# Moving the gated sum into x of the mixing stage from VectorE to GpSimd, between the row scatters

**Trace summary.** One profiled execution on the slowest core, in us unless ns is written; L12 is line 12 of the kernel. 1 busy time (PEld: TensorE's weight loads), 2 busy tenths in 40 slices (PEclk: granted clock), 3 DMA queues, 4 the chain that ended last, 5 costly groups with the idle time before them and its releaser, 6 DMA issues. The chain is left out here.

```text
span 2173.4 us, 43722 instructions
## 1 busy us (share of the span) xinstructions
PE 1657.8 (76%) x13719; PEld 1287.7 (59%) x13719; DVE 1572.9 (72%) x4219; ACT 1336.7 (62%) x3202; POOL 1133.5 (52%) x1241
## 2 busy tenths in 40 slices
PE   6588888888756649489975777777776742999995
PEld 5466767667624434246653555555556541999994
DVE  7689898898838854278977999999654542555555
ACT  4577787787817972168754888888354331655551
POOL 3267777777600017623325888888525454444440
PEclk8699999999956659789987999999865555999998
DMA  3000000000041113331100000000311112222216
GB/s 111 17 2 2 2 2 2 2 2 2 2 189 37 37 35 45 49 119 59 49 1 0 1 1 1 1 1 1 158 34 36 33 40 59 69 66 65 64 55 240
DMA packets 84930, 92.00 MB, mean 42 GB/s; under 512 B 11696, under 2 KB 69040, under 8 KB 84000
## 3 DMA queue, kind: packets, MB, share of 16 engines
q1 hardware_dynamic: 67840, 62.77, 9.1%
q0 software_dynamic: 14560, 22.24, 3.9%
q10 hardware_dynamic: 2304, 4.20, 0.5%
HBM read 46.25 MB, written 42.91 MB: 41 GB/s over the span
## 5 line engine op out<-in xcount | busy, mean ns | idle before, releaser
L2289 POOL TENSOR_TENSOR delta_A<-delta_A,delta_sW 128x256 f32<-128x256 f32 x256 | 194.1, 758 | 78.1 <-ACT delta_sW L2136 50.7
L2059 PE MATMUL delta_u<-delta_m,tables_sb 128*128 128x256 f32 x512 | 166.4, 407 | 81.3 <-DVE delta_m L2209 81.3
L2909 POOL DMA_INDIRECT choice_rows<-ffn_y,ffn_xg x135 | 129.2, 957 | 171.0 <-DVE ffn_y L3016 166.2
L586 PE MATMUL attn_out<-attn_turned,attn_v_diag 64*64 64x256 f32 (+7 forms) x4096 | 164.3, 317 | 35.6 <-DVE attn_turned L746 35.2
L586 PEld LDWEIGHTS attn_out<-attn_turned,attn_v_diag 64*64 64x64 f32 x4096 | 146.9, 150 | 63.4 <-issue 47.1
L650 ACT ACTIVATE attn_p_geo<-attn_kp_wide,attn_geo_cols 128x32 f32<-128x32 f32 (+6 forms) x448 | 179.9, 508 | 0.0
L663 ACT ACTIVATE attn_p_att<-attn_score,attn_mx 128x32 f32<-128x32 f32 (+7 forms) x512 | 149.3, 392 | 48.6 <-DVE attn_mx L734 48.6
L2136 ACT ACTIVATE delta_sW<-delta_W,tables_sb 128x256 f32<-128x256 f32 x256 | 126.6, 506 | 78.8 <-DVE delta_W L2231 74.8
L2059 PEld LDWEIGHTS delta_u<-delta_m,tables_sb 128*128 128x128 f32 x512 | 87.2, 190 | 131.7 <-DVE delta_m L2209 124.9
L2055 PE MATMUL delta_u<-delta_v_own,tables_sb 128*128 128x256 f32 x512 | 153.6, 382 | 8.7 <-DVE xnT L2196 8.7
L2866 POOL DMA_INDIRECT rows<-mix_rows,mix_slot x128 | 123.9, 968 | 54.6 <-issue 50.3
(11 more groups left out here) (398 smaller groups left out, 4788.2 us busy)
## 6 DMA issues: line engine op xcount, KB each, us to landing
ffn_xg<-rows SPq DMA_DIRECT2D x135, 66.0 KB
acc<-route_zero SPq DMA_DIRECT2D x10, 832.0 KB
comb_rows<-choice_rows SPq DMA_DIRECT2D x32, 256.0 KB
rows<-route_rows SPq DMA_DIRECT2D x8, 640.0 KB, 3.4
load_rows<-in_x SPq DMA_DIRECT2D x16, 256.0 KB, 4.7
bT<-acc SPq DMA_DIRECT2D x16, 256.0 KB, 4.1
qT<-acc SPq DMA_DIRECT2D x16, 256.0 KB, 4.4
x_kept<-xT SPq DMA_DIRECT2D x16, 256.0 KB, 3.4
```

Of the source, the lines that this page charges most:

```text
L586: last = nc.tensor.matmul(O[HALF * gr:HALF * gr + HALF, pair, kind * T + SLOT * n:kind * T + T], v_diag[rows, gr, n], turned[rows, kind, g ...
L2059: nc.tensor.matmul(corrections(h, pp % 2), g.t("same_head"), m1[:, h].rearrange("p t d b -> p (t d b)"), start=False, stop=True).then_inc( ...
L2289: nc.gpsimd.tensor_tensor(A[:, t % 8], A[:, (t - 1) % 8], sW[:, t % RING], ALU.add).then_inc(k.A, 1)
L2909: nc.gpsimd.indirect_dma_start(g.choice_rows, bass.IndirectOffsetOnAxis(xg[:, n % RING, D:D + 1].bitcast(U32), 0), y[:, n % RING, :], None ...
```

**Old kernel.**

| | before |
|---|---|
| time, median of 3 runs | 2172.45 us (2170.69 to 2174.25) |
| the profiled execution: own time, span | 2175.19 us, 2173.4 us |
| mean granted TensorE clock | 0.856 of full speed |
| busy over the span: PE, PEld, DVE, ACT, POOL | 76%, 59%, 72%, 62%, 52% |
| the mixing stage, first GpSimd instruction to last scatter issued | 1552.6 to 1828.1 us |
| busy in 1698 to 1730 us (one round and a little): PE, DVE, ACT, POOL | 22.4, 16.3, 11.5, 16.0 us of 32 |
| granted clock in that stretch | 0.62 |

**Task.**

```python
B, T, D = 32, 256, 128            # x is kept by channel as [128, B * T]
x  = x + gate1[b] * mixed         # attention output, per batch b
h4 = norm(x) * scale2[b] + shift2[b]
x  = x + gate2[b] * h4            # the sum that moves
# h4 also goes, normalized, to the router (top 2 of 8 experts) and to the expert rows
```

**Patch.** The four sums of a round, one VectorE instruction each, become four pairs on GpSimd: a product of h4 and the gate into a tile `gated`, and a sum of that into x, with a semaphore wait between the two and one between pairs. The pairs of round i + 1 are issued in `send(i)`, behind its scatters number 0, 1, 3 and 5; the pairs of round 0 stand ahead of the first `send`. `skipped` now counts batches, so ScalarE waits for twice the count.

```diff
--- before.py
+++ after.py
@@ -2318,6 +2318,7 @@
     LAST = NCH // PAR - 1
     PIECES = 4
     FLIGHT = 3
+    SKIPS = (0, 1, 3, 5)
     with Scope(nc, "mix") as s:
         w_out = s.sb("w_out", [128, D])
         router = s.sb("router", [128, E1])
@@ -2335,6 +2336,7 @@
         mixed = s.sb("mixed", [128, PAR, CH])
         unit = s.sb("unit", [128, PAR, TILES, D])
         h4 = s.sb("h4", [128, PAR, CH])
+        gated = s.sb("gated", [128, T])
         rows = s.sb("rows", [128, 2, PAR, TILES, K1, ROW1])
         ids = s.sb("ids", [128, N // 128, K1], U32)
         slot = s.sb("slot", [128, N // 128 * K1], U32)
@@ -2374,7 +2376,7 @@
         logits, counts = small[:, 0:SIDE * E1], small[:, SIDE * E1:(2 * SIDE + 1) * E1]
         c = s.sems("w_in w_ready x_first x_rest up_in up_scaled down_in consts picks region filled spare_in fills_in table ids_made"
                    " heads heads_read row_sums sums_read norm_v guess newton shift stats moments narrow narrow_out"
-                   " logits scored route mask placed counted owned ranked exp named slots")
+                   " logits scored route mask placed counted owned ranked exp named slots gated")
         k = [s.sems("sq0 wide on out_made mixed x_added by_token unit by_channel modulated sq2 turned rows_read skipped",
                     par) for par in range(PAR)]
         sent = list(s.sems("sent0 sent1 sent2").values())
@@ -2562,7 +2564,7 @@
                 act.wait_ge(k[par].by_channel, i + 1)
                 if i > 0:
                     act.wait_ge(k[par].turned, i)
-                    act.wait_ge(k[par].skipped, i)
+                    act.wait_ge(k[par].skipped, BPC * i)
                 for j in range(BPC):
                     b = i * (PAR * BPC) + par * BPC + j
                     last = nc.scalar.activation(h4[:, par, j * T:(j + 1) * T], front[par][:, j * T:(j + 1) * T],
@@ -2705,17 +2707,6 @@
                     last = nc.vector.bn_aggr(moments[:, j, :], stats[:, j, :])
                 last.then_inc(c.moments, 1)
 
-            def skip(i):
-                for par in both:
-                    dve.wait_ge(k[par].modulated, i + 1)
-                    dve.wait_ge(k[par].by_token, i + 1)
-                    for j in range(BPC):
-                        b = i * (PAR * BPC) + par * BPC + j
-                        x = g.keptT[:, bass.ds(b * T, T)]
-                        last = nc.vector.scalar_tensor_tensor(x, h4[:, par, j * T:(j + 1) * T],
-                                                              g.mod[:, 1, 5, bass.ds(b, 1)], x, ALU.mult, ALU.add)
-                    last.then_inc(k[par].skipped, 1)
-
             def choose(i):
                 then = Chain(dve, c.route, ROUTE, i)
                 for par in both:
@@ -2824,8 +2815,6 @@
                     share(b - 1, then)
                 if b + 1 <= LAST:
                     statistics(b + 1)
-                if 0 <= b <= LAST:
-                    skip(b)
 
         @block.gpsimd
         def _(pool):
@@ -2843,6 +2832,22 @@
             nc.gpsimd.tensor_scalar(fill[:, :, D:D + 1].bitcast(U32), fill_id[:, :, None], float(K1 * N), None, ALU.add)\
                 .then_inc(c.filled, 1)
 
+            def skip(i, n):
+                par, j = divmod(n, BPC)
+                if j == 0:
+                    pool.wait_ge(k[par].modulated, i + 1)
+                    pool.wait_ge(k[par].by_token, i + 1)
+                b = i * (PAR * BPC) + n
+                x = g.keptT[:, bass.ds(b * T, T)]
+                if n > 0:
+                    pool.wait_ge(k[(n - 1) // BPC].skipped, BPC * i + (n - 1) % BPC + 1)
+                elif i > 0:
+                    pool.wait_ge(k[PAR - 1].skipped, BPC * i)
+                nc.gpsimd.tensor_tensor(gated[:, :], h4[:, par, j * T:(j + 1) * T],
+                                        g.mod[:, 1, 5, bass.ds(b, 1)].to_broadcast([128, T]), ALU.mult).then_inc(c.gated, 1)
+                pool.wait_ge(c.gated, i * (PAR * BPC) + n + 1)
+                nc.gpsimd.tensor_tensor(x, x, gated[:, :], ALU.add).then_inc(k[par].skipped, 1)
+
             def send(i):
                 first = i * SIDE
                 if i > 1:
@@ -2865,6 +2870,12 @@
                                 pool.wait_ge(sent[at % FLIGHT], 16 * (at // FLIGHT))
                             nc.gpsimd.indirect_dma_start(g.rows1, bass.IndirectOffsetOnAxis(slot[:, at:at + 1], 0),
                                                          rows[:, i % 2, par, j, n, :], None).then_inc(sent[at % FLIGHT], 16)
+                            of_round = at - first * K1
+                            if i < LAST and of_round in SKIPS:
+                                skip(i + 1, SKIPS.index(of_round))
+
+            for n in range(PAR * BPC):
+                skip(0, n)
             for i in range(0, LAST + 1):
                 send(i)
             pool.wait_ge(c.up_scaled, PIECES)
```

**After the run.** Faster: a run takes 0.62% less time than it did.

| | before | after |
|---|---|---|
| time, median of 10 runs | 2174.58 us (2168.20 to 2179.57) | 2161.80 us (2155.94 to 2163.43) |
| ratio | | 0.9938, 95% interval 0.9925 to 0.9951 |
| span of the profiled execution | 2173.4 us | 2160.9 us |
| first scatter of round 0 | 1600.64 us | 1601.81 us |
| first scatter of round 1 | 1635.54 us | 1633.63 us |

All of the difference lies in the mixing stage, which ends 13.5 us earlier. It is 1.2 us later at the first scatter, gains 3.1 us to the start of round 1 and 18.0 us over the next four rounds, and gives back 6.5 us from round 5 on.

A forecast was written before the change was run, and what follows sets the result against it. It took a chain between engines, none full, and GpSimd's scatters at the end to bound the mixing stage. 10.4 us of tail less 4 us for the removed sums gave 6.4 us slower: 2179 us, between 2164 and 2200 us.

The forecast's parts named there:

- idle for 4.65 us: VectorE before the product that needs TensorE's widening products, at 1711.96 us: 4.65 us idle, called unexplained by this work.
- a rival: Five middle rounds: scatters hold up VectorE and ScalarE, longer runs add up to 6.9 us each; near 2210 us, no own chance.
- the removal of VectorE's sums: VectorE between statistics and roots: four sums, 1.64 us a round, little on the path; 0.5 us a round, about 4 us.
- Its way to a faster kernel: Roots lead the round: all 1.6 us return in 8 rounds (13 us), tail costs 6 us; 2165 us; faster had chance 0.24.
- the tail: GpSimd at the stage's end: pairs overrun send 5's idle time by 3.5 us, add 6.9 us in send 6; 10.4 us.
- GpSimd's idle time in the middle rounds: GpSimd ahead of the middle rounds' scatters, 5.90 us idle ahead of send 5: the added 6.9 us about fill it.
- GpSimd's reads would hold up VectorE's roots: VectorE's roots, beside GpSimd's new pairs: GpSimd's new SBUF reads may hold them up; no size given.

**Why the prediction was wrong.**

The main cause of the gain of 13 us (ratio 0.9938) is that the new GpSimd work breaks up the train of row scatters at the time when TensorE's completion signals for the widening and projecting products are due. While GpSimd issues scatters back to back, signals of TensorE that are due more than some 6 us into the run come up to 13 us late, and VectorE and ScalarE wait for them. With breaks behind scatters 0, 1, 3 and 5 of a round's 16 those signals come on time. Pairs of the same size on idle tiles, with the sums left on VectorE, took the kernel to 2163.4 us (ratio 0.9926), and waits for the landing of the scatter at the same places, with no work added at all, to 2160.9 us (0.9919). The same pairs behind scatters 12 to 15 left it at 2173.1 us (0.9976, interval up to 1.0005). The granted clock is not the cause: in rounds 1 to 4 it was 0.57 before and 0.63 after, and with VectorE's sums left out it was 0.65 while those rounds stayed 2.3 us longer than after's.

Point by point:

- The prediction saw that VectorE stood idle for 4.65 us for no reason that the work of the chain explained, and then left this idle time as it was in its sum. That is the step that failed. This idle time was the largest term: VectorE's product that needs the widening products (`mix_on`) waited 60.1 us in the scatters' stretch before and 26.3 us after, and ScalarE's copy of the projection 47.2 and 5.8 us. The four rounds from 1 to 4 became 18.0 us shorter together, where the forecast had 2 us for them.
- As a rival it said that the scatters might hold the engines up until the end of a run, and that a longer run would then cost up to 6.9 us in each of five rounds. The first half was near the truth. The second half had the sign wrong: what holds the signals is a run without a break, so a run with breaks is longer and holds less. Rounds went from 31.0 to 26.5 us.
- It priced the removal of VectorE's sums at 0.5 us a round, 4 us in all. With the sums left out, and ScalarE's wait for them, the kernel took 2166.3 us, 9 us less (4 to 15 us by the interval of the ratio): the price lay at the low end, at about half of the measured median. Next to the breaks the removal is worth nothing that can be told: 0.9938 with the sums moved and 0.9926 with the sums left on VectorE. Both kernels have rounds that GpSimd's own work fills.
- Its way to a faster kernel, at 2165 us, had all 1.6 us of VectorE's sums come back in each of 8 rounds and a tail of 6 us. The time comes near the measured one, and so does the tail (6.5 us), but the way is another: the four rounds from 1 to 4 alone gained 18.0 us, 4.5 us each, and the gain was there with the sums left on VectorE. That the two times are close is luck.
- It said that the added pairs would about fill GpSimd's idle time in the middle rounds. That idle time is indeed gone: GpSimd's cast ahead of the scatters waited 5.90 us for VectorE in such a round before and does not wait after. But four pairs add only 4.7 us to a round of GpSimd (26.4 us with them, 21.7 us without). The rounds before were 31.0 us long, so the rest of the idle time went because the chain of the other engines had become shorter, not because the pairs filled it.
- It priced the tail at 10.4 us. From the first scatter of round 5 to the last scatter the stage takes 75.1 us instead of 68.6 us, so the term was 6.5 us. A pair runs for 1.43 us where 1.7 us was forecast, and the gap before the next scatter shrinks from 0.30 to 0.15 us, so that a pair costs 1.2 us (a quarter of 4.7 us).
- It feared that GpSimd's reads would hold up VectorE's roots. They did (a root's product of 128x144 took 410 ns on average after and 308 ns before), and the choice of experts and the first gated sum too (235 to 443 ns for one of the choice's products, and four sums of 128x256 took 2.17 us instead of 1.67 us in three rounds), but the round had room for it. The Trainium skill, "SBUF — State Buffer", section "Who interferes with whom", says that a VectorE instruction with two inputs in SBUF contends with a GpSimd instruction that reads SBUF. The trace agrees: all of these read two tiles in SBUF, and with breaks of the same number but no arithmetic on GpSimd they kept their times (307 ns for the root's product and 226 ns for the choice's).

What stays open is how the scatters hold up TensorE's signals. The trace models the ends of matmuls, so it can't tell a product that ends late from a signal that is sent late. No run separated the issue on GpSimd from the traffic that it makes. It was not tried whether fewer or shorter breaks keep the gain.

**What to carry to other kernels.**

An idle time with all its inputs recorded as ready is not a constant to be left out of the sum: set the semaphore's increments beside the ends of the work that carries them, and see which other engine's activity the delay goes with. Where GpSimd issues indirect scatters back to back, as here, try short breaks, or other work of GpSimd, at the places where signals of TensorE are due that lead the round; only this kernel was measured. Work moved to another engine can pay by where it stands in that engine's queue more than by what it takes off the first one, and the same work on idle data in the same places tells the two apart.

**What the runs showed of the hardware.**

- TensorE's semaphore increments were up to 12.8 us late while GpSimd issued scatters every 1.27 us; outside this stretch 1 of 1537 recorded ones was over 1 us late (1.3 us). In the experts' stage 135 scatters are issued too, with waits between them (166.2 us in all for VectorE's output), and the signals there come on time but for that one.
- In the runs of scatters before, the earliest late signal was due 5.7 us into its run, and the latest that was still on time 7.3 us into it. 16 of the 26 late ones came 1.2 to 2.8 us after the last scatter of their run. In the round that starts at 1700.6 us a signal due 4.6 us into the run was on time and one due 7.3 us into it was 4.0 us late. In after, a signal due at 1731.8 us, some 6 us behind the last pair, was on time, and the next, 2.1 us later, was 7.7 us late.
- The Trainium skill, "SBUF — State Buffer", section "Who interferes with whom", says, where it treats SBUF's ports, that TensorE and ScalarE never wait on anyone. No run here shows a wait at a port. What the trace shows is that TensorE's signals reach the others late beside GpSimd's scatters, by 155.7 us in sum over the 26 late ones of the kernel before.
